# Distance-weighted attention and sign FFN on 8 cores: add and reciprocal of the row sums one block later, projection parts 3-2-3, no products with zeros

## The diff under test

The add of epsilon and the reciprocal of the row sums move from the block of the turning to the next block. A projection group in three parts is cut into 3, 2 and 3 products instead of 3, 3 and 2; groups in four parts are as before. The products with zeros are no longer issued (29 groups of four).

```diff
@@ group_part
-            c0, c1 = (NCH * part + parts - 1) // parts, (NCH * (part + 1) + parts - 1) // parts
+            cuts = [0, 3, 5, 8] if parts == 3 else [0, 2, 4, 6, 8]
+            c0, c1 = cuts[part], cuts[part + 1]
@@ tensor_prog, main loop
             if late >= 0:
-                weighted_v(late + 1, (0, 1), 0 if early or extra and 0 <= j < 62 else 4)
+                weighted_v(late + 1, (0, 1))
@@ vector_prog
             sums = pA[n % 2][r0:r0 + 64, :]
             vector.transpose(out=sums, in_=sums).then_inc(s_n, 1)
+
+        def inverse_sums(n):
+            a0 = 64 * ((n // 4) % 2)
+            r0 = 64 - a0
+            sums = pA[n % 2][r0:r0 + 64, :]
             vector.wait_ge(s_n, 5 * n + 1)
             vector.tensor_scalar(out=rinv[a0:a0 + 64, :],
                                  in0=sums.rearrange("p (j c) -> p j c", c=32)[:, :, 0],
@@
                 if k % 8 == 0:
                     sums_turned(n)
+                elif k % 8 == 1:
+                    inverse_sums(n)
                 elif k % 8 == 2:
                     inverse_spread(n)
@@ tail, t == 1
                 sums_turned(NACC - 1)
+                inverse_sums(NACC - 1)
                 inverse_spread(NACC - 1)
```

## The computation

```python
# X: (4, 4096, 1024) f32, 16 heads, Q, K, V, G of 64 each; EPS = 1e-4
x = X
P = layernorm(x) @ W_in + b_in                 # 1024 -> 16 * 256
Q, K, V, G = split(P.reshape(b, t, 16, 256))   # per head
W = (EPS + cdist(Q, K)) ** -2
W = W / (EPS + W.sum(-1, keepdims=True))
x = x + (G * (W @ V)) @ W_out + b_out
x = x + layernorm(x) @ sign(weight).T
```

## The kernel as it stood

| | us |
|---|---|
| median of 3 runs (lowest, highest) | 2109.98 (2109.42, 2110.02) |
| profiled execution | 2110.02 |
| its span, slowest core | 2108.4 |
| spans of the 8 cores | 2105.7 to 2108.4 |
| ACT busy | 1978.6 (94%) |
| POOL busy | 1899.2 (90%) |
| DVE busy | 1753.6 (83%) |
| PE busy | 1701.6 (81%) |
| granted TensorE clock, mean of each core | 0.986 to 0.989 |

### Its profile

One profiled execution on the slowest core, in us unless ns is written; L12 is line 12 of the kernel. 1 busy time (PEld: TensorE's weight loads), 2 busy tenths in 40 slices (PEclk: granted clock), 3 DMA queues, 4 the chain that ended last, 5 costly groups with the idle time before them and its releaser, 6 DMA issues.

```text
span 2108.4 us, 27858 instructions; the slowest of 8 cores (2105.7 to 2108.4 us)
## 1 busy us (share of the span) xinstructions
PE 1701.6 (81%) x7228; PEld 602.5 (29%) x7228; DVE 1753.6 (83%) x2003; ACT 1978.6 (94%) x1705; POOL 1899.2 (90%) x578
## 2 busy tenths in 40 slices
PE   5988877887788877887788878887788877898988
PEld 2422222222222222222222222222322232222334
DVE  6878888888888888888888888888888888888886
ACT  4699999999999999999999999999999999999974
POOL 4389999999999999999999999999999999999930
PEclk9999999999999999999999999999999999999999
DMA  8500101001010101001010101001010002500022
GB/s 241 149 4 1 26 1 26 1 1 26 6 21 0 26 1 26 1 1 26 1 26 1 26 1 26 0 1 26 1 26 0 16 1 68 178 31 1 1 90 100
DMA packets 16453, 63.59 MB, mean 30 GB/s; under 512 B 3120, under 2 KB 3504, under 8 KB 15152
## 3 DMA queue, kind: packets, MB, share of 16 engines
q1 hardware_dynamic: 13088, 49.75, 8.1%
q0 software_dynamic: 3216, 12.06, 3.3%
HBM read 50.93 MB, written 8.39 MB: 28 GB/s over the span
## 4 chain that ended last, share of the span: by engine, by line
ACT 49%; issue 22%; DVE 14%; PE 13%; ACTq 1%; DMA 1%; DVEq 0%; SPq 0%
ACT yr L885 27%; ACT yr L891 21%; DVE yr L689 9%; PE pS L407 5%; PE pp L331 3%; PE pA L508 2%; PE pp L556 2%; DVE pA L722 1%; DMA xst<-x 1%; PE pS L529 1%; ACTq L880 1%; PE pA L512 1%; DVE bns L673 1%; PE pS L380 1%; DVE bns L795 0%
## 5 line engine op out<-in xcount | busy, mean ns | idle before, releaser
L977 POOL TENSOR_TENSOR wr<-yr 128x2048 bf16<-128x2048 f32 x512 | 1841.3, 3600 | 61.2 <-ACT yr L891 50.1
L689 DVE SCALAR_TENSOR_TENSOR yr<-yr,pS 128x1024 f32<-128x1024 f32 x1024 | 1206.5, 1218 | 284.1 <-ACT yr L885 277.0
L885 ACT ACTIVATE yr<-pS 128x1024 f32<-128x1024 f32 x1024 | 1009.2, 1042 | 36.7 <-PE pS L407 31.7
L891 ACT ACTIVATE yr<-yr 128x2048 f32<-128x2048 f32 x512 | 988.8, 1932 | 0.0
L407 PE MATMUL pS<-Qh,Kh 68*128 68x512 bf16 x2048 | 617.4, 383 | 361.7 <-DVE yr L689 360.0
L508 PE MATMUL pA<-wr,Vs 128*128 128x512 bf16 x2048 | 701.5, 384 | 0.4 <-POOL wr L977 0.4
L407 PEld LDWEIGHTS pS<-Qh,Kh 68*128 68x128 bf16 x2048 | 143.1, 97 | 779.7 <-issue 752.2
L508 PEld LDWEIGHTS pA<-wr,Vs 128*128 128x128 bf16 x2048 | 187.6, 97 | 312.3 <-issue 118.1
L331 PE MATMUL pp<-XnT,Wvg 128*128 128x512 bf16 x768 | 222.9, 379 | 0.9 <-ACT Vs L854 0.9
L331 PE MATMUL pp<-XnT,Wkq 128*128 128x512 bf16 x768 | 211.3, 382 | 1.6 <-ACT XnT L869 0.9
L331 PEld LDWEIGHTS pp<-XnT,Wkq 128*128 128x128 bf16 x768 | 73.0, 97 | 94.8 <-issue 25.7
(11 more groups left out here) (73 smaller groups left out, 785.4 us busy)
## 6 DMA issues: line engine op xcount, KB each, us to landing
xst<-x SPq DMA_DIRECT2D x32, 512.0 KB, 5.7
xt<-x SPq DMA_DIRECT2D x16, 512.0 KB, 13.8
y<-xt SPq DMA_DIRECT2D x16, 512.0 KB, 2.6
Kh<-st SPq DMA_DIRECT2D x14, 512.0 KB
Wkq<-w_kq POOLq DMA_DIRECT2D x8, 512.0 KB, 6.3
Wvg<-w_vg POOLq DMA_DIRECT2D x8, 512.0 KB, 6.3
wffn<-w_ffn SPq DMA_DIRECT2D x1, 4096.0 KB, 36.8
Qh<-st SPq DMA_DIRECT2D x14, 256.0 KB
```

Of the source, the lines that this page charges most:

```text
L689: vector.scalar_tensor_tensor(out=yr[:, o:o + 1024], in0=yr[:, o:o + 1024], scalar=0.5 / EPS, in1=pS[u % 2][:], op0=ALU.add, op1=ALU.mult) ...
L885: scalar.activation(out=yr[:, o:o + 1024], in_=pS[u % 2][:], func=AF.Abs_reciprocal_sqrt).then_inc(s_p1, 1)
L891: scalar.activation(out=yr[:, o:o + 2048], in_=yr[:, o:o + 2048], func=AF.Abs_reciprocal_sqrt, bias=EPS * EPS, scale=2.0 * EPS).then_inc(s ...
L977: gpsimd.tensor_tensor(out=wr[b % YB][:], in0=yr[:, o:o + 2048], in1=yr[:, o:o + 2048], op=ALU.mult).then_inc(s_sq, 1)
```

## A guess before measuring

The prediction took ScalarE to set the pace of the long middle stage, at 3.60 to 3.61 us a block undisturbed. Its sum was 2110 - 22 - 2 - 6 + 4 = 2084 us, range 2068 to 2103.

## On the chip

The kernel now needs 1.8% less time.

| | before | after |
|---|---|---|
| median, us | 2109.86 | 2072.93 |
| ratio after / before (95% interval) | | 0.9824 (0.9805 to 0.9844) |
| span of the profiled execution, us | 2108.4 | 2070.8 |
| ACT busy, us | 1978.6 | 1969.1 |
| PE busy, us | 1701.6 | 1684.2 |

The change takes 36.9 us, 1.8%, out of the kernel, inside the stated range and 11 us more than the forecast of 2084. One of the four executions of the changed kernel took 2116.13 us, with the cores of one die at a lower granted clock (0.85 against 0.98); such executions count in the medians of this document and not in its ratios.

What follows compares the result with a forecast made beforehand.

Steps and rivals of the forecast that it cites:

- some 57 us of the middle stage are disturbances: Long middle stage: 512 blocks take about 3.72 us each against 3.60 to 3.61 undisturbed; some 57 us lost, from VectorE.
- About 49 meetings of evacuation, turning, add and reciprocal: Block starts on VectorE: seven meetings in each of seven head pairs, about 0.7 us each, or 34 us.
- Moving add and reciprocal takes 22 of these 34 us: Blocks of the turning: VectorE's pass starts about 0.6 us sooner, just ahead of ScalarE's need; 22 us of 34 gained.
- The products with zeros delay the scores at the boundaries: Head-pair boundaries: four such products delay scores 1.27 us; five boundaries give 5 us back, a tail group of 0.98 us goes.
- strongest case for slower: Without zeros, half clock through boundaries, next projections, last pair and tail: over 30 us lost, 2118 us; slower 0.09.
- Quiet blocks and tail at half clock cost 4 us: Eleven quiet blocks of the last pair, until now at clock 1.00, and the tail may fall to half clock: 4 us charged.
- Cutting the projection groups into 3, 2 and 3 products gives 2 us: Second scores come 0.21 us earlier in 84 blocks; 2 us gained.

## Review

### Why the forecast was right in direction and short in size

The main cause of the 37 us is the move of the add of epsilon and the reciprocal out of the block of the turning. With that edit alone the kernel took 2071.92 us against 2109.29. In a turning block VectorE works ahead of its passes on the evacuation, the turning, the add and the reciprocal; the scores wait for these passes and ScalarE for the scores. With both steps there the pass started 0.18 us behind ScalarE's third pass and the block took 4.34 us; with the reciprocal alone moved it started 0.18 us ahead and the block took 3.99; with both moved 0.57 us ahead and it took 3.61, the pace of an undisturbed block.

1. ScalarE sets the pace at 3.6 us a block, and some 57 us of the middle stage are disturbances: right. Summed over 511 blocks the kernel lost 59.6 us beyond 3.607 us a block before and 21.8 after, and what follows the start of the last score pass stayed at 102 us.

2. About 49 meetings of evacuation, turning, add and reciprocal cost 0.7 us each, 34 us: right. The blocks behind the turnings lost 31.4 us away from the six earlier boundaries of head pairs, and some 4.4 more (estimated at the same 0.73 each) at these; the one turning of eight that meets no evacuation or square lost about 0.1 us.

3. Moving add and reciprocal takes 22 of these 34 us: this is the term that was mis-sized. The edit alone brought 37 us. Two things were missed. First, the forecast itself had the pass getting ahead of ScalarE's need, so there was no ground for leaving a third of the stall: with this edit alone 27.7 of 31.4 us went. Second, the eighth turning of a pair, the seventh of the costly meetings, lies three blocks ahead of each boundary of head pairs, and the boundary's loss hung on it: the six boundaries went from 13.5 to 2.4 us with this edit alone, of which some 4.4 us are that meeting's own stall and the rest, about 7, came with the clock. There, in the kernel before, the late pass left TensorE idle for 1.82 us while no projections filled the gap, the granted clock fell to half, and two score products took 1.01 us instead of 0.59. The chain of delay ran from VectorE through TensorE's clock to ScalarE. Time at half clock between blocks 8 and 446 shrank from 41.8 to 10.7 us a core with this edit alone (mean of the 8 clock records); with the reciprocal alone moved it was 37.1 us, and the boundaries lost 8.7. The Trainium skill says of a full clock and a half one, under "Wait — 56ns, not 53.3ns?" in "TensorE: Matmul & The Clock Gate", that back-to-back matmuls of 512 columns start 215.7 and 426.7 ns apart. The traces agree: two such products take about 0.21 us more than one at full clock (0.59 against 0.38) and about 0.43 more at half (1.06 against 0.63).

4. The products with zeros delay the scores at the boundaries, and leaving them out gives 5 us there and 1 us in the tail: wrong in its outcome. With only the zeros left out the kernel took 2111.78 us against 2109.29 (ratio 0.9997, 0.9970 to 1.0025). The group of 1.92 us and ScalarE's wait of 1.27 us were true readings, and that time was regained: the last two blocks of the pairs lost 5.7 us instead of 13.0. But the clock had fallen 3 us before these products, and without them it stayed at half into the next pair's projections (0.57 instead of 1.00 granted from 822 to 826 us on core 0), where the first three blocks lost 4.8 us instead of 0.4. That is the course of the forecast's strongest case for slower, at a small price; the sum counted only the gain. So the boundaries returned 3 us (13.5 to 10.5), and the quiet blocks around the start of the last pair, which have neither projections nor output projections, lost 2.5. In the tail the missing 0.98 us on the chain gave 0.2: from the start of the last score pass on 102.4 us before and 102.2 in the changed kernel, which has 7.3 us at half clock there instead of 0.3.

5. Quiet blocks and tail at half clock cost 4 us: the fall of the clock came as feared, 34.1 us a core at half clock in the quiet stretch instead of 2.6, but at a price of about 2 us (2.7 lost there, 0.4 with the zeros put back from block 447 on). At half clock the eight products of such a block still nearly fit in, so ScalarE's gaps are small (9.75 of 10 us busy at a granted clock of 0.50). In all, leaving out the zeros made the change worse: with them put back everywhere it took 2068.04 us instead of 2072.93. By the medians that is 4.9 us, by the lowest executions 4.7, and by the traces 3.7, of which 2.2 lie in the quiet blocks and 1.5 at the boundaries; the intervals of the ratios to the kernel before, 0.9737 to 0.9836 and 0.9805 to 0.9844, meet.

6. Cutting the projection groups into 3, 2 and 3 products gives 2 us: it gave 3.5 alone (ratio 0.9972, 0.9950 to 0.9993). Beside the moved add and reciprocal it gave 3.9 by the medians (2071.92 against 2068.04) and 2.7 by the traces, with intervals that overlap.

The forecast of 2084 was thus short by 15 us in the move of add and reciprocal, short by 2 in the split, and too hopeful by 7 in the zeros, which were counted as a net gain of 2 and cost 4.9. The strongest case for slower, over 30 us lost to the half clock, did not come: at the earlier boundaries half clock lasted 13.7 us at most, in the clock records of all cores, and then the projections ran at full clock.

What stays open: the 21.8 us still lost are not taken apart; no run moved the two steps at the turning ahead of the boundary alone, so the split of the boundaries' loss into stall and clock is an estimate; and why some boundaries on some cores keep the full clock without zeros and others don't was not tried.

### What to carry to other kernels

When a side task shares a queue with the pass that frees a double buffer, size it by its worst meeting and not by its mean. Here a step of half a microsecond moved into a block with slack gave back nearly all of the lateness beyond that slack, and what the lateness had done to the clock as well. When a loss stands beside a low clock, look at what left TensorE idle just before it fell; the filler work that runs slowly after the fall did not cause it, and taking it out can keep the clock down for longer. Judge filler products both ways, in the old kernel and in the mended one: here taking them out cost nothing clear of the noise in the first and 3.7 to 4.9 us in the second.

### What the runs showed of the hardware

Half clock was cheaper than expected where TensorE has little to do: 34 us of it in the quiet stretch cost about 2 us. And a stall of VectorE's queue acted on TensorE's clock: with one VectorE edit and the same TensorE program (add and reciprocal moved, nothing else), the mean granted clock of core 0 rose from 0.986 to 0.994. The granted clock stood at either of two levels, 1.2 and 2.4 GHz, in all clock records of the eight traces kept here, with all eight cores at work.
